# Attention scores from 32-row slices of a stacked key tensor, in place of zero-filled key copies

### Which function is being tuned?

```python
# 2048 tokens, width 256, 16 query heads of 16 in 4 groups; x: (1, 2048, 256)
q, k, v = rope(x_n @ Wq + bq), rope(x_n @ Wk + bk), x_n @ Wv + bv   # x_n = layernorm(x)
attn = einsum('bikgd,bjkd->bkgij', q, k) * D ** -0.5                  # k: key group, g: head in it
attn = where(causal, attn, finfo.min)
p = softmax(attn.astype(float32)).astype(bfloat16)
x = x + layernorm(einsum('bkgij,bjkd->bikgd', p, v) @ Wo)
x = x + layernorm(ffn_hadamard(layernorm(x)))
x = x + layernorm(decay_mixing(layernorm(x)))
x = x + layernorm(eight_experts(layernorm(x)))
```

### What does the change do?

`kstack` holds all 2048 keys of each group, with the group's keys on each of the four sets of 32 partitions, and `kz` with its zeroing and its DMAs is gone. The score matmuls read only the 32 partitions of their head, of keys and of queries. In a `max` item the two score matmuls come first and the two mask matmuls behind them. The normalized inputs of later blocks, which lay in unused parts of `kz`, have a buffer of their own.

```diff
         r2 = ctx.enter_context(ExitStack())
 
         ktok = sb(r2, "ktok", [P, TB, G * R * HP], BF16)
-        kstack = sb(r2, "kstack", [P, G, B], BF16)
+        kstack = sb(r2, "kstack", [P, G, T], BF16)
         qkv = sb(r2, "qkv", [P, TB, NQKV], BF16)
         rot1 = sb(r2, "rot1", [P, TB, 20 * DH], BF16)
         rot2 = sb(r2, "rot2", [P, TB, 20 * DH], BF16)
...
         mask_q = sb(r2, "mask_q", [P, P], BF16)
         mask_k = sb(r2, "mask_k", [P, P], BF16)
         wo = sb(r2, "wo", [P, KC, D], BF16)
-        kz = sb(r2, "kz", [P, G, R, T], BF16)
-
-        xn_tile = lambda b, t: (xn[:, t, :] if b == 0 else
-                                kz[:, b - 1, t // 2, B * (NB - 1) + D * (t % 2):B * (NB - 1) + D * (t % 2 + 1)])
+        xn_later = sb(r2, "xn_later", [P, NB - 1, TB, D], BF16)
+
+        xn_tile = lambda b, t: xn[:, t, :] if b == 0 else xn_later[:, b - 1, t, :]
         qtok = [sb(r2, f"qtok{i}", [P, TB, G * R * HP], BF16) for i in range(2)]
         v = sb(r2, "v", [P, NT, G * HP], BF16)
         pexp = [sb(r2, f"pexp{i}", [P, B], BF16) for i in range(PEXP)]
...
         for name in (
                 "ld_const ld_x0 ld_x1 ld_x2 ld_x3 ld_w ld_small "
                 "ld_13_0 ld_13_1 ld_13_2 ld_13_3 ld_2 "
-                "padded zeroed "
+                "padded "
                 "ve_ready sd_ready rs_ready "
                 "xn_ready roped "
-                "kz_first kz_loaded "
                 "max_full max_read exp_full exp_done "
                 "negmax_ready pv_done o_evac "
                 "misc_full misc_drained "
...
             ld(temp[:], a["temp"].broadcast_to([P, 1]), "ld_small")
             ld(wr_raw[:], a["wr"].rearrange("(c p) e -> p c e", p=P), "ld_small")
             for it in plan1:
-                if it == ("kT", 0, 0):
-
-                    sp.wait_ge(S["misc_drained"], misc_no[it] + 1)
-                    sp.wait_ge(S["zeroed"], 1)
-                    for r in range(R):
-                        sp.dma_start(kz[HP * r:HP * (r + 1), 0:2, r, 0:B],
-                                     kstack[HP * r:HP * (r + 1), 0:2, :]).then_inc(S["kz_first"], 16)
-                elif it[0] == "kT" and it[2] == 1:
-                    b = it[1]
-                    g0 = 0 if b else 2
-
-                    sp.wait_ge(S["misc_drained"], misc_no[it] + 1)
-                    sp.wait_ge(S["zeroed"], b + 1)
-                    for r in range(R):
-                        sp.dma_start(kz[HP * r:HP * (r + 1), g0:G, r, B * b:B * (b + 1)],
-                                     kstack[HP * r:HP * (r + 1), g0:G, :]).then_inc(S["kz_loaded"], 16)
-                elif it[0] == "prep13":
+                if it[0] == "prep13":
                     j = it[1]
                     if j >= 2:
                         sp.wait_ge(S["prep13_done"], j - 1)
...
                 last.then_inc(S["roped"], 1)
 
         def gpsimd_stage1(pool, link):
-            def zero_block(b):
-                if b == 1:
-                    nc.gpsimd.memset(qtok[1][:].bitcast(U32), 0).then_inc(S["padded"], 1)
-                    pool.wait_ge(S["padded"], 2)
-                nc.gpsimd.memset(kz[:, :, :, B * b:B * (b + 1)].bitcast(U32), 0).then_inc(S["zeroed"], 1)
-                pool.wait_ge(S["zeroed"], b + 1)
-
             link(nc.gpsimd.memset(half[:], 0.5))
             for it in plan1:
                 if it[0] == "ln_apply" and it[1][0] == "post":
...
                         link(nc.gpsimd.memset(ktok[:].rearrange("p t (h d) -> p (t h) d", d=HP)[:, :, DH:DH + 2], 1.0))
                         nc.gpsimd.memset(v[:], 1.0).then_inc(S["padded"], 1)
                         pool.wait_ge(S["padded"], 1)
-                        zero_block(0)
                         link(nc.gpsimd.memset(minus_half[:], -0.5))
-                        zero_block(1)
+                        nc.gpsimd.memset(qtok[1][:].bitcast(U32), 0).then_inc(S["padded"], 1)
+                        pool.wait_ge(S["padded"], 2)
                 elif it[0] == "rope" and it[1] >= 2:
-                    if it[1:] == (NB - 1, 0):
-                        pool.wait_ge(S["misc_full"], misc_no[("xT", NB - 1)] + 1)
-                        zero_block(NB - 1)
                     rope(pool, link, *it[1:])
-                elif it == ("qT", 3):
-                    zero_block(2)
                 elif it[0] == "decay":
                     decay(pool, link)
                 elif it[0] == "prep13":
...
                     cp(qkv[:, t, :], misc_of(it)[:, 0:NQKV]).then_inc(S["misc_drained"], 1)
                 elif kind == "kT":
                     b, h = it[1:]
-                    if b and h == 0:
-                        act.wait_ge(S["kz_first"], 16 * R)
-                        act.wait_ge(S["kz_loaded"], 16 * R * b)
-                    cp(kstack[:, 2 * h:2 * h + 2, :], misc_bf_of(it)).then_inc(S["misc_drained"], 1)
+                    cp(kstack[:, 2 * h:2 * h + 2, B * b:B * (b + 1)], misc_bf_of(it)).then_inc(S["misc_drained"], 1)
                 elif kind == "qT":
                     s = it[1]
                     if s >= 2:
...
                     t, pr, c, w = max_tiles(s)[i]
                     if i == 0:
                         pe.wait_ge(S["misc_drained"], misc_no[("qT", s)] + 1)
-                        if s < 2:
-                            pe.wait_ge(S["kz_first"], 16 * R)
-                        else:
-                            pe.wait_ge(S["kz_loaded"], 16 * R * (qb + 1))
+                        pe.wait_ge(S["misc_drained"], misc_no[("kT", qb, g // 2)] + 1)
                     n = max_no[it]
                     if n >= 2:
                         pe.wait_ge(S["max_read"], n - 1)
                     ps = pair[n % 2]
                     diag = c == qb
                     for j in range(2):
-                        m = mm(ps[:, j, 0:w], qt[s % 2][:, P * t:P * (t + 1)], kz[:, g, 2 * pr + j, B * c:B * c + w],
+                        rows = slice(HP * (2 * pr + j), HP * (2 * pr + j + 1))
+                        m = mm(ps[:, j, 0:w], qt[s % 2][rows, P * t:P * (t + 1)], kstack[rows, g, B * c:B * c + w],
                                start=True, stop=not diag)
-                        if diag:
-                            m = mm(ps[:, j, w - P:w], ident_b[:], mask_q[:], start=False, stop=True)
+                    for j in range(2 if diag else 0):
+                        m = mm(ps[:, j, w - P:w], ident_b[:], mask_q[:], start=False, stop=True)
                     m.then_inc(S["max_full"], 1)
                 elif kind == "exp":
                     s, i = it[1:]
...
                         pe.wait_ge(S["exp_done"], n - 1)
                     ps = pair[2][:, n % 2, c0:B]
                     diag = kt >= TB * qb
-                    m = mm(ps, kz[:, g, r, P * kt:P * (kt + 1)], qmt[(s + half) % 2][:, c0:B],
+                    rows = slice(HP * r, HP * (r + 1))
+                    m = mm(ps, kstack[rows, g, P * kt:P * (kt + 1)], qmt[(s + half) % 2][rows, c0:B],
                            start=True, stop=not diag)
                     if diag:
                         m = mm(ps[:, 0:P], ident_b[:], mask_k[:], start=False, stop=True)
```

### What did one profiled run look like?

How to read it: one execution, slowest core, us unless ns; L and a number is a source line. 1 busy time by engine, 2 the same in 40 slices (tenths; PEclk the granted TensorE clock), 3 DMA queues, 4 the chain that set the end, 5 groups by cost and what they waited for, 6 DMA issues and landing times.

```text
span 941.2 us, 13347 instructions
## 1 busy us (share of the span) xinstructions
PE 823.2 (87%) x4689; PEld 515.4 (55%) x4740; DVE 631.3 (67%) x1150; ACT 557.7 (59%) x1047; POOL 406.3 (43%) x445
## 2 busy tenths in 40 slices
PE   1477799889888989999988998989989999999994
PEld 0244344434333333433325876768768778778883
DVE  7877888888888989999704566576774474462211
ACT  1156498769878779899895455545533443443322
POOL 6101759105930304000002566357656665756763
PEclk9689899999999999999999999999999999999998
DMA  3001000200001000000000000013111011011000
GB/s 96 23 1 24 13 34 1 68 1 1 3 22 46 1 1 1 25 22 1 1 1 1 23 23 24 21 59 108 60 46 45 23 46 46 23 46 45 23 0 22
DMA packets 20306, 25.18 MB, mean 27 GB/s; under 512 B 2800, under 2 KB 18672, under 8 KB 19216
## 3 DMA queue, kind: packets, MB, share of 16 engines
q1 hardware_dynamic: 20240, 24.34, 8.2%
HBM read 20.07 MB, written 2.16 MB: 24 GB/s over the span
## 4 chain that ended last, share of the span: by engine, by line
PE 54%; DVE 27%; ACT 8%; issue 6%; POOL 4%; DMA 1%; SPq 0%; ACTq 0%; POOLq 0%; DVEq 0%
DVE pmax L742 12%; PE pair L935 10%; PE pair L918 8%; PE pair L1426 4%; PE pair L1427 4%; PE pair L1428 4%; PE tail L950 3%; PE pair L1389 3%; ACT pexp L821 3%; PE pair L1390 3%; PE pair L1391 3%; PE pair L1420 2%; PE pair L1421 2%; DVE dtmp L692 1%; POOL act L1136 1%
## 5 line engine op out<-in xcount | busy, mean ns | idle before, releaser
L821 ACT ACTIVATE pexp<-pair 128x512 bf16<-128x512 f32 (+3 forms) x640 | 322.5, 534 | 80.8 <-PE pair L938 55.0
L742 DVE TENSOR_REDUCE pmax<-pair 128x2 f32<-128x1024 f32 (+3 forms) x320 | 327.4, 1060 | 57.1 <-PE pair L918 36.9
L935 PE MATMUL pair<-qmt,kz 128*128 128x512 bf16 (+3 forms) x611 | 212.0, 355 | 14.9 <-ACT pexp L821 8.3
L918 PE MATMUL pair<-kz,qt 128*128 128x512 bf16 (+3 forms) x618 | 177.2, 357 | 34.0 <-DVE pmax L742 25.5
L1263 DVE TENSOR_TENSOR act<-act,pair 128x512 f32<-128x512 f32 x96 | 65.8, 686 | 189.5 <-ACT act L1176 189.4
L1107 POOL TENSOR_TENSOR hid<-act,hid 128x512 fp32r<-128x512 f32 x96 | 125.5, 1308 | 136.3 <-ACT hid L1148 136.3
L1148 ACT ACTIVATE hid<-act 128x512 fp32r<-128x512 f32 x96 | 60.5, 630 | 142.9 <-POOL act L1136 120.6
L935 PEld LDWEIGHTS pair<-qmt,kz 128*128 128x128 bf16 x640 | 62.4, 98 | 128.6 <-ACT pexp L821 93.1
L640 POOL TENSOR_TENSOR sdb<-veb,half 128x4 bf16<-128x4 bf16 x12 | 12.4, 1032 | 225.1 <-DVE veb L684 225.1
L1136 POOL TENSOR_TENSOR act<-act,wb 128x512 f32<-128x512 f32 x64 | 88.4, 1381 | 46.7 <-DVE act L1263 46.7
L918 PEld LDWEIGHTS pair<-kz,qt 128*128 128x128 bf16 x640 | 58.6, 100 | 80.0 <-DVE pmax L742 45.1
(11 more groups left out here) (199 smaller groups left out, 1390.7 us busy)
## 6 DMA issues: line engine op xcount, KB each, us to landing
wb<-router_rows SPq DMA_DIRECT2D x8, 1024.0 KB, 4.6
stage<-in_wg SPq DMA_DIRECT2D x8, 256.0 KB, 2.7
stage<-in_wu SPq DMA_DIRECT2D x8, 256.0 KB, 3.0
stage<-in_wd SPq DMA_DIRECT2D x8, 256.0 KB, 5.1
out_x<-x SPq DMA_DIRECT2D x4, 512.0 KB, 2.9
kz<-kstack SPq DMA_DIRECT2D x12, 128.0 KB, 2.4
x<-in_x SPq DMA_DIRECT2D x4, 256.0 KB, 3.3
stage<-in_w1t SPq DMA_DIRECT2D x2, 512.0 KB, 4.0
```

The lines of the kernel that those rows point to most:

```text
L742: nc.vector.tensor_reduce(pmax[s % 2][:, R * t + 2 * pr:R * t + 2 * pr + 2, c], pair[max_no[it] % 2][:, :, 0:w], AX.X, ALU.max).then_inc(S ...
L821: nc.scalar.activation(pexp[n % PEXP][:, c0:B], pair[2][:, n % 2, c0:B], ACT.Exp, scale=DH ** -0.5).then_inc(S["exp_done"], 1)
L918: m = mm(ps[:, j, 0:w], qt[s % 2][:, P * t:P * (t + 1)], kz[:, g, 2 * pr + j, B * c:B * c + w], start=True, stop=not diag)
L935: m = mm(ps, kz[:, g, r, P * kt:P * (kt + 1)], qmt[(s + half) % 2][:, c0:B], start=True, stop=not diag)
```

### What were the times without the change?

| what | value |
|---|---|
| time, median of 3 (lowest, highest) | 945.74 us (943.51, 946.23) |
| profiled execution, span | 941.2 us |
| PE / PEld busy | 823.2 us / 515.4 us |
| VectorE (DVE) busy | 631.3 us |
| ScalarE (ACT) busy | 557.7 us |
| GpSimd (POOL) busy | 406.3 us |
| max matmuls L918, maxima L742 | 177.2 us, 327.4 us |
| exp matmuls L935, exponentials L821 | 212.0 us, 322.5 us |
| mask matmuls L921 and L938, 256 of each | 53.4 us, 55.8 us |
| filling `kz`, 12 DMAs, issue to landing | 2.4 us each |
| chain that ended last | PE 54%, DVE 27%, ACT 8%, issue 6%, POOL 4% |

### Faster or slower?

The kernel now needs 16.4% more time.

The changed kernel takes 1100.36 us, median of 4 runs (1099.58 to 1101.24), against 945.11 us for the kernel before (median of 4): a ratio of 1.1641, with a 95% interval of 1.1625 to 1.1658. It is 155 us slower, where 938 us had been forecast, and 985 us as the upper end.

What follows compares the result with a forecast made beforehand. In the attention PE, DVE and ACT were taken as nearly level, PE gains counting only where others wait. 945.7 - 18 (pairs, start) + 10 (shape changes) = 938 us, 8 times in 10 between 905 and 985 us.

Steps and rivals of the forecast that it cites:

- The sum: Whole kernel: 945.7 us less 18 us of gains plus 10 us for array shape changes, giving 938 us.
- strongest rival: Attention: clock partly at 1.2 GHz, 45 us over a third of 640 exp matmuls, about 985 us; slower overall 0.38.
- expected gain of some 12 us: Attention max items: side-by-side head pairs remove about a third of DVE's 35.3 us of waiting, 12 us.
- one change of array shape: Attention, mask matmuls between 32-row ones: each switch of array shape was taken to cost 0.1 us.
- the 77 us: Attention: PE cost at most of 2 shape changes in each of 256 exp and 128 max items; 10 us charged.
- the start: Start of the kernel: losing the zeroing and a key DMA of 2.4 us saves about 3 us.

### Why was the prediction wrong?

**The main cause: TensorE ran the attention at 1.2 instead of 2.4 GHz, because its score matmuls use only 32 of 128 rows.** A 512-column matmul went from 0.39 to 0.60 us, the untouched product with the values as well (389 to 603 ns). The attention, from the first matmul of the maxima's scores to the last product with the values, grew from 466 us (32.8 to 499.2) to 627 us (25.4 to 652.9). That the rows can do it was shown apart from the attention, in one run. In a block of matmuls on the same 32 rows, back to back and after 16.7 us at 2.4 GHz, the clock fell to 1.2 GHz at 100% busy, and a following block over all rows brought it back. A block that went round all four sets of 32 rows, about four at once, kept it. The Trainium skill says (TensorE: Matmul & The Clock Gate, Part 1) that the clock is set by how busy the engine has been. By that rule, an engine that is busy all the time should be at full clock. The trace disagrees, with a granted clock of 0.50 at 21.00 of 21.00 us busy in that block, so busy time alone doesn't tell it. Three other explanations fell. With half of the maxima's score matmuls left out and all rows in use, the clock held (387 ns). With 1131 changes of array shape more than before and nearly all work on full rows it held (389 ns). With only the exponentials' score matmuls on 32 rows, and none of a pair side by side, it was lost for most of the attention (1165.6 us).

**The step that failed: the clock was taken to hold, and its loss was priced as a tail.** The sum had no term for the clock. The prediction named it as its strongest rival, at 985 us, but charged only a third of the 640 exp matmuls with 0.21 us each, 45 us. Nearly all of the attention ran at 1.2 GHz, and that is worth about 130 us (an estimate, worked out below). It struck every matmul: mask matmuls went from 222 to 287 ns, transposes and products with the values likewise. TensorE then became the bound, and DVE's waits for the maxima's score matmuls rose from 35 to 118 us.

**Rightly said: two heads of a pair run side by side.** A pair took 0.61 us at 1.2 GHz, where two over all rows, one after another, took 1.03 to 1.06 in the run with only the exp matmuls on 32 rows. With both heads put on the same rows, so that they can't, the kernel took 1168.8 us instead of 1100.4. The two started together in 235 of the 320 pairs. The expected gain of some 12 us also had the right size, as far as a stand-in shows it: with every second of these matmuls left out and all rows in use, the kernel before took 929.1 instead of 944.2 us at an unchanged clock, 15 us less (6 to 22 by the interval). It is only smaller than what the clock costs. One gain was overlooked: 234 of the 640 exp matmuls started beside a max matmul on other rows. No run prices that at 2.4 GHz.

**Rightly sized for one change of array shape, too small for the sum.** 0.1 us was assumed for each change, and about 0.1 us measured (0.15 us from a 32-row to a full matmul, 0.07 us between two of one shape, for 128 columns). The Trainium skill (TensorEngine Tiling (Array Packing), Key Properties) says that a change of tiling mode drains the engine; the trace agrees, with this 0.1 us. The count was right too, 768 expected and 779 in the trace (1128 against 349). But only 10 of the 77 us were charged to the path. With the exp matmuls alone on 32 rows, a stretch that ran at 2.4 GHz took 109.7 us for work that takes 100.1 us in the kernel before; on 466 us that would be about 45 us (an estimate from this stretch). A kernel with 1131 changes more than before, all scores on full rows, and its clock at 2.4 GHz, took 62 us longer; at that rate 779 changes are 43 us. So with the clock held, about 45 us of shape changes would have stood against 15 us from the pairs, 7 at the start, and the exp matmuls beside pairs, which have no price. A gain at a held clock is doubtful by these numbers, and not ruled out.

**Too small: the start.** About 3 us were expected; the first max matmul starts 7.3 us earlier (25.44 against 32.77 us). The wait of 3.1 us for the first key DMA is gone, and the first key transposes start 4.1 us earlier (22.35 against 26.47). Of the 4.1 us, 3.3 lie in four normalizing steps of VectorE, 5.70 us before and 2.38 after. The fourth started within 0.01 us of GpSimd's first zeroing of the copies (3.54 us) and took 3.61 us, and without that zeroing it takes 0.27. The prediction counted the zeroing and the DMA, but not the VectorE step beside the zeroing. Its 2.4 us for a key DMA is that of the twelve of 128 KB; the first block of keys came by eight of 64 KB, 2.0 us each.

**The account.** Attention +161 us, start -7 us, together +154 of the 157 us between the two profiled spans. Of the 161 us, shape changes have about 45, and the pairs give back about 15, which leaves about 130 for the clock, and more by what the exp matmuls beside pairs give back. This split is an estimate, as no run had the changed kernel at 2.4 GHz.

**Still open:** how work on few and on all rows adds up. Adding 320 full matmuls to the changed kernel did not bring 2.4 GHz back (1225 us and more), while 48 alternations of a full and a 32-row matmul, begun at 2.4 GHz, kept it. The kernel with only its exp matmuls on 32 rows ran mostly at 1.2 GHz but went up by itself several times, the longest from 474 to 603 us, in the same loop. What decides between the two there is not known.

### What carries over to other kernels?

Zero-filled operands over all 128 rows look like waste, but they kept TensorE at 2.4 GHz; the only work wholly on 32-row matmuls that kept the clock here was the block that went round all four sets of rows, at 0.055 us a matmul, and it is not shown that a whole kernel can be laid out so. Before such a change, count the changes of array shape at 0.1 us each along the engine's order, and put the case that every matmul of the stage takes its 1.2 GHz time into the range. Read the clock from the durations of a matmul that the change doesn't touch.

### What did the runs show that was not expected?

- The clock can be low while the engine is busy without a gap: 1.2 GHz at 21.00 of 21.00 us, on 32 rows.
- The granted clock in the profile can read 1.00 while durations are those of 1.2 GHz: 606 ns for 512 columns between 94 and 235 us after the change, and in two of the experiments through the whole attention. In each of these traces the first clock record comes later (265.2, 727.4 and 804.0 us), and the column reads 1.00 up to it.
- Putting only half of the score matmuls on 32 rows (the exp ones) was as slow as, or slower than, all of them: 1165.6 against 1100.4 us, since the max matmuls over all rows also ran at 1.2 GHz for most of the time, one after another. The kernel that put both heads of a pair on the same rows, and so lost that overlap too, took 1168.8 us.
- A VectorE step that started within 0.04 us of a GpSimd memset ended within 0.1 us of it. The fourth normalizing step took 3.61 us beside a memset of 3.54 us and 0.27 us without it; the second took 1.90 us beside the memset of `v` (1.86 us), in both kernels. No run isolated this.
